# Linear attention and the third layer as two chains, and both MLPs of a sequence in one place

**Trace summary.** The page is one execution under the profiler, slowest core; times in us unless marked ns, Lnnn a source line. Parts: engine busy times, 40 slices in busy tenths (PEclk is TensorE's granted clock), DMA queues, the critical chain, the costliest instruction groups (busy, mean ns, idle before and its releaser), DMA issues.

```text
span 4620.9 us, 58737 instructions
## 1 busy us (share of the span) xinstructions
PE 4110.3 (89%) x22492; PEld 3339.5 (72%) x22492; DVE 2276.4 (49%) x5516; ACT 2078.1 (45%) x5255; POOL 566.5 (12%) x806
## 2 busy tenths in 40 slices
PE   6888999899989989999989999989998999999886
PEld 5677777777777777777777777777777777777774
DVE  3455445544445554546454455454455544454542
ACT  3444444444444444444444444444444444444422
POOL 0011111111111011111011111011111111110111
PEclk9999999999999999999999999999999999999987
DMA  4000000000000000000000000000000000000000
GB/s 167 12 4 14 14 14 10 11 7 14 14 14 10 10 8 14 14 10 14 10 8 14 14 10 13 5 14 14 14 10 12 6 14 14 14 10 10 5 10 6
DMA packets 33430, 69.56 MB, mean 15 GB/s; under 512 B 4192, under 2 KB 12384, under 8 KB 32384
## 3 DMA queue, kind: packets, MB, share of 16 engines
q1 hardware_dynamic: 33152, 65.81, 4.7%
HBM read 57.31 MB, written 8.49 MB: 14 GB/s over the span
## 4 chain that ended last, share of the span: by engine, by line
PE 70%; DVE 20%; ACT 6%; issue 2%; POOL 1%; DMA 0%; SPq 0%; DVEq 0%; POOLq 0%
PE ps_b L420 9%; PE ps_m L420 6%; PE ps_m L412 6%; PE ps_t L485 6%; PE ps_s L465 6%; PE ps_b L412 5%; PE ps_b L429 5%; PE ps_p L412 5%; PE ps_t L404 4%; PE ps_m L429 4%; DVE probs L1062 3%; PE ps_b L404 3%; PE ps_p L451 3%; PE ps_m L578 2%; DVE neg_max L1054 2%
## 5 line engine op out<-in xcount | busy, mean ns | idle before, releaser
L787 ACT ACTIVATE probs_t<-ps_t 128x512 f32<-128x512 f32 x512 | 306.1, 598 | 887.9 <-PE ps_t L404 887.9
L781 ACT ACTIVATE probs<-ps_s,neg_max 128x256 f32<-128x256 f32 x1024 | 476.8, 474 | 439.2 <-DVE neg_max L1054 438.7
L1054 DVE TENSOR_REDUCE neg_max<-ps_s 128x2 f32<-128x512 f32 x512 | 351.1, 686 | 471.3 <-PE ps_s L465 471.3
L451 PE MATMUL ps_p<-ha,w_wqkv 128*128 128x256 f32 x2048 | 489.3, 382 | 3.7 <-ACT ha L764 2.3
L1062 DVE TENSOR_SCALAR probs<-probs,row_rec 128x256 f32<-128x256 f32 x1024 | 461.3, 492 | 18.2
L451 PEld LDWEIGHTS ps_p<-ha,w_wqkv 128*128 128x128 f32 x2048 | 370.8, 191 | 47.5 <-ACT ha L764 2.9
L404 PE MATMUL ps_b<-masks,tmp_back 128*128 128x128 f32 x768 | 147.2, 323 | 258.8 <-DVE tmp_back L1031 159.6
L465 PE MATMUL ps_s<-qk 64*128 64x256 f32 x2048 | 313.7, 427 | 53.7 <-ACT qk L776 52.0
L465 PEld LDWEIGHTS ps_s<-qk 64*128 64x128 f32 x2048 | 194.3, 206 | 192.4 <-issue 105.1
L485 PE MATMUL ps_t<-probs_t,v 128*64 128x256 f32 x2048 | 329.3, 450 | 0.0
L404 PE MATMUL ps_t<-masks,probs 128*128 128x128 f32 x2048 | 322.2, 280 | 7.3 <-issue 2.5
(11 more groups left out here) (197 smaller groups left out, 7374.3 us busy)
## 6 DMA issues: line engine op xcount, KB each, us to landing
adj<-in_adj SPq DMA_DIRECT2D x32, 440.0 KB, 4.4
xa<-in_x SPq DMA_DIRECT2D x32, 256.0 KB, 2.7
mod_rows<-mod_rows_scratch SPq DMA_DIRECT2D x32, 256.0 KB, 3.7
out<-tmp_back SPq DMA_DIRECT2D x32, 256.0 KB, 2.1
w_w<-in_w SPq DMA_DIRECT2D x4, 1024.0 KB, 11.0
g_msa<-mod_rows_scratch SPq DMA_DIRECT2D x32, 128.0 KB, 2.9
cond_row<-in_cond SPq DMA_DIRECT2D x32, 128.0 KB, 3.4
tmp<-in_w_mod SPq DMA_DIRECT2D x13, 256.0 KB, 2.8
```

Source lines behind the costliest of these rows:

```text
L451: last = mm(bank_p[:, c, :], w["wqkv"][:, kk, c * INNER + k * P:c * INNER + k * P + P], ha[:, kk, :], start=(kk == 0), stop=(kk == 1))
L781: last = go(probs[:, hd % 2, tt, :], ps_s[:, hd % 2, tt * TOK:(tt + 1) * TOK], ACT.Exp, bias=neg_max[:, hd % 4, tt:tt + 1], accum_out=row_ ...
L787: go(probs_t[:, hd % 2], ps_t[:].rearrange("p (a b) -> p a b", a=2), ACT.Copy).then_inc(probs_copied, 1)
L1054: V.tensor_reduce(neg_max[:, hd % 4, :], ps_s[:, hd % 2, :].rearrange("p (a b) -> p a b", a=2), AX.X, ALU.max, negate=True).then_inc(max_r ...
```

**Timings so far.**

- median of three runs: 4627.02 us (4624.61 to 4634.73)
- the profiled execution's own time: 4622.96 us
- its span in the profile: 4620.9 us
- TensorE (PE) busy: 4110.3 us, 89%
- VectorE (DVE) busy: 2276.4 us, 49%
- ScalarE (ACT) busy: 2078.1 us, 45%
- GpSimd (POOL) busy: 566.5 us, 12%
- chain of work that ended last: PE 70%, DVE 20%, ACT 6%, issue 2%, POOL 1%

**Task.**

```python
def _L0_cond_ref(x, c, W_mod, b_mod, W_qkv, W_out, b_out, W1, b1, W2, b2):
    ...
    mod = jax.nn.silu(c) @ W_mod + b_mod
    sh_msa, sc_msa, g_msa, sh_mlp, sc_mlp, g_mlp = jnp.split(mod, 6, axis=-1)
    x = x + g_msa * _attention(_modulate(_layernorm(x), sh_msa, sc_msa), W_qkv, W_out, b_out)
    x = x + g_mlp * _ff(_modulate(_layernorm(x), sh_mlp, sc_mlp), W1, b1, W2, b2)
    return x

def _L1_cond_ref(...):                      # graph attention, 16 heads, 20 keys, two directions
    ...
    rel = jax.nn.relu(output)
    return exp_v + rel

def _L2_cond_ref(...):                      # linear attention, 16 heads of 16
    xn = layer_norm(x, norm_g, norm_b)
    q = (xn @ Wq + bq).reshape(B, T, H, dh)
    k = (xn @ Wk + bk).reshape(B, T, H, dh)
    v = (xn @ Wv + bv).reshape(B, T, H, dh)
    q = jax.nn.softmax(q, axis=-1)
    k = jax.nn.softmax(k, axis=1)
    ctx = jnp.einsum('bnhd,bnhl->bhdl', k, v)
    y = jnp.einsum('bnhd,bhdl->bnhl', q, ctx).reshape(B, T, D)
    ...
    h = layer_norm(y, sn_g, sn_b) * (1.0 + scale) + shift
    h = jax.nn.silu(h) @ out_W + out_b
    return x + gate_msa * h

def _L3_cond_ref(...):                      # one-head attention and an MLP
    h = film(rmsnorm(x, norm1_w), cond, film1_w, film1_b)
    ...
    x = x_in + (out @ proj_w + proj_b)
    x_in = x
    h = film(rmsnorm(x, norm2_w), cond, film2_w, film2_b)
    h = jax.nn.gelu(h @ mlp_w1 + mlp_b1, approximate=False) @ mlp_w2 + mlp_b2
    return x_in + h
```

**Modification.** The back part is split into "lin" (linear attention) and "l3" (third layer), each with its own counting semaphores, tiles, statistics and normalised features. The steps get other places: the first norm of the linear attention goes from places 5 and 6 to place 1 (of the next body's work, where `x3` is complete), its products spread over places 2 to 11; the third layer's second part runs from place 15 over the border of the body to place 3; all sixteen up and down products of the two MLPs stand in place 4. Places 5 and 6 keep no product beside those of the front. Copies of columns into `cols_a`, `cols_mid` and `cols_back` are left out (ScalarE reads `col_table` itself), the gated bias rows are multiplied as one row instead of two copies, and the residuals are added in place in `x3` and `x_back`. The third layer's output product goes to the other PSUM bank, and two waits between the chains guard the shared banks.

```diff
 STEPS = {
-    (1, "A"): (("end", "proj3"), ("mid", "attn_proj")),
-    (2, "A"): (("end", "z4"),),
-    (2, "C"): (("mid", "z0"), ("end", "norm_t4"), ("end", "xr6")),
-    (3, "C"): (("mid", "norm_t0"), ("mid", "xr2")),
-    (4, "C"): (("end", "up3_0"), ("mid", "up0"), ("end", "up3_1"), ("end", "down3_0"), ("mid", "up1"), ("mid", "down0"),
-               ("end", "down3_1"), ("mid", "down1")),
-    (5, "C"): (("end", "up3_2"), ("mid", "up2"), ("end", "up3_3"), ("end", "down3_2"), ("mid", "up3"), ("mid", "down2"),
-               ("end", "down3"), ("back", "stats1"), ("mid", "down")),
-    (6, "A"): (("back", "z1"),),
-    (6, "C"): (("back", "norm_t1"), ("mid", "x2_t"), ("back", "xr4")),
-    (7, "A"): (("back", "lin_q"), ("back", "lin_k")),
-    (7, "C"): (("mid", "self_feat"),),
-    (8, "A"): (("back", "lin_v"), ("back", "lin_k_t")),
-    (8, "C"): (("mid", "self_t"), ("back", "lin_q_t"), ("back", "lin_ctx")),
-    (9, "A"): (("mid", "gat_kvw"), ("mid", "gat_k")),
-    (9, "C"): (("back", "lin_y"),),
-    (10, "A"): (("back", "z2"),),
-    (10, "C"): (("back", "norm_t2"),),
+    (1, "A"): (("lin", "stats1"), ("lin", "z1"), ("end", "o3"), ("mid", "attn_proj")),
+    (1, "C"): (("lin", "norm_t1"),),
+    (2, "A"): (("end", "proj3"),),
+    (2, "C"): (("mid", "z0"), ("lin", "lin_k")),
+    (3, "A"): (("end", "z4"), ("lin", "lin_kexp")),
+    (3, "C"): (("mid", "norm_t0"), ("end", "norm_t4"), ("lin", "lin_q"), ("mid", "xr2"), ("end", "xr6")),
+    (4, "A"): (("end", "up3_0"), ("mid", "up0")),
+    (4, "C"): (("end", "up3_1"), ("end", "down3_0"), ("mid", "up1"), ("mid", "down0"), ("end", "up3_2"), ("end", "down3_1"),
+               ("mid", "up2"), ("mid", "down1"), ("end", "up3_3"), ("end", "down3_2"), ("mid", "up3"), ("mid", "down2"),
+               ("end", "down3"), ("mid", "down")),
+    (5, "A"): (("lin", "lin_qexp"),),
+    (7, "A"): (("lin", "lin_v"), ("lin", "lin_k_t"), ("lin", "xr4")),
+    (7, "C"): (("mid", "x2_t"),),
+    (8, "A"): (("lin", "lin_q_t"), ("lin", "lin_ctx")),
+    (8, "C"): (("mid", "self_feat"),),
+    (9, "A"): (("lin", "lin_y"),),
+    (9, "C"): (("mid", "self_t"),),
+    (10, "A"): (("mid", "gat_kvw"), ("mid", "gat_k"), ("lin", "z2")),
+    (10, "C"): (("lin", "norm_t2"),),
     (11, "A"): (("mid", "gat_q0"), ("mid", "gat_q1")),
-    (11, "C"): (("back", "lin_out"),),
-    (12, "A"): (("back", "z3"), ("mid", "gat_s0")),
-    (13, "A"): (("back", "norm_t3"), ("mid", "gat_s1"), ("back", "xr5")),
-    (13, "C"): (("back", "q3"), ("back", "k3")),
+    (11, "C"): (("lin", "lin_out"),),
+    (12, "A"): (("l3", "z3"), ("mid", "gat_s0")),
+    (13, "A"): (("l3", "norm_t3"), ("mid", "gat_s1"), ("l3", "xr5")),
+    (13, "C"): (("l3", "q3"), ("l3", "k3")),
     (14, "A"): (("mid", "gat_e00"), ("mid", "gat_e01")),
-    (14, "C"): (("back", "v3"), ("back", "s3")),
-    (15, "A"): (("mid", "gat_o0"), ("mid", "gat_e10"), ("back", "p3_n")),
-    (15, "C"): (("back", "p3_t"),),
-    (16, "A"): (("mid", "gat_e11"),),
-    (16, "C"): (("back", "o3"),),
+    (14, "C"): (("l3", "v3"), ("l3", "s3")),
+    (15, "A"): (("mid", "gat_o0"), ("mid", "gat_e10")),
+    (15, "C"): (("l3", "p3_n"),),
+    (16, "A"): (("mid", "gat_e11"), ("l3", "p3_t")),
     (17, "A"): (("mid", "gat_o1"),),
 }
...
+                def lin_k():
+                    pe.wait_ge(act_lin, A("norm_h1"))
+                    return to_features(back(1), h_lin, w["w_lk"])
 
                 def lin_q():
-                    pe.wait_ge(act_back, A("norm_h1"))
-                    return to_tokens(back(1), h_back, w["w_lq"])
-
-                def lin_k():
-                    return to_features(back(0), h_back, w["w_lk"])
+                    pe.wait_ge(act_lin, A("lin_kexp"))
+                    return to_tokens(back(1), h_lin, w["w_lq"])
 
                 def lin_v():
-                    pe.wait_ge(dve_back, D("lin_qb"))
-                    return to_tokens(back(1), h_back, w["w_lv"])
+                    return to_tokens(back(1), h_lin, w["w_lv"])
 
...
                 def lin_k_t():
-                    pe.wait_ge(act_back, A("lin_kexp"))
+                    if b > 0:
+                        pe.wait_ge(dve_l3, count_at(DVE_L3, "out", b - 1))
...
 
                 def proj3():
-                    pe.wait_ge(act_back, A("o3_c"))
-                    return to_tokens(back(1), tile_b(3), w["w_p3"])
+                    pe.wait_ge(act_l3, A("o3_c"))
+                    return to_tokens(back(0), tile_l3(1), w["w_p3"])
...
                 def up(j):
                     def run():
-                        pe.wait_ge(act_back, A("norm_h4") if j == 0 else A(f"gelu3_{j - 1}"))
-                        return to_features(back(1), h_back, w["w1_3"], first=j * 256)
+                        pe.wait_ge(act_l3, A("norm_h4") if j == 0 else A(f"gelu3_{j - 1}"))
+                        if j == 0 and b + 1 < BATCH:
+                            pe.wait_ge(dve_lin, count_at(DVE_LIN, "lin_qb", b + 1))
+                        return to_features(back(1), h_l3, w["w1_3"], first=j * 256)
...
             def prelude_z(i):
 
                 if later(i):
-                    dve.wait_ge(ha_ready, i)
-                else:
-                    dve.wait_ge(setup_dve, SETUP_DVE)
-                V.tensor_copy(cols_a[:], col_table[:, i, 0, :, :]).then_inc(cols_a_ready, 1)
+                    dve.wait_ge(za_turned, i)
                 dve.wait_ge(rstd_a_ready, i + 1)
...
 
                 def attn_proj():
-                    dve.wait_ge(act_mid, b * len(ACT_MID) + 1)
-                    V.tensor_copy(cols_mid[:], col_table[:, b, 1, :, :]).then_inc(dve_mid, 1)
-                    dve.wait_ge(dve_mid, D("cols0"))
                     dve.wait_ge(gate_in, 16 * b + 16)
                     dve.wait_ge(pe_mid, PE("attn_proj"))
...
                             dve.wait_ge(dve_mid, D("gat_acc1"))
-                            if later(b):
-                                dve.wait_ge(dve_back, step_at(DVE_BACK, "z1", b - 1))
-                                dve.wait_ge(pool_back, step_at(POOL_BACK, "xr4", b - 1))
                             V.scalar_tensor_tensor(x3[:], tile(5), 0.0, x_mid[:], ALU.max, ALU.add).then_inc(dve_mid, 1)
...
 
                 def stats1():
-                    dve.wait_ge(act_back, b * len(ACT_BACK) + 1)
-                    V.tensor_copy(cols_back[:], col_table[:, b, 2:5, :, :]).then_inc(dve_back, 1)
-                    dve.wait_ge(dve_back, D("cols2"))
                     dve.wait_ge(dve_mid, step_at(DVE_MID, "x3", b))
...
+                    tt_(x_back[:], x_back[:], x3[:], ALU.add).then_inc(dve_lin, 1)
+                    dve.wait_ge(dve_lin, D("x4"))
+                    stats_l3(3, b)
...
+                    dve.wait_ge(pool_l3, PO("xr5"))
+                    dve.wait_ge(pe_l3, PE("proj3"))
+                    tt_(x_back[:], back(0), x_back[:], ALU.add).then_inc(dve_l3, 1)
+                    dve.wait_ge(dve_l3, D("x5"))
+                    stats_l3(4, b)
...
-                G.tensor_tensor(x_resid[:], per_tile(g_msa[:]), per_tile(row("b_out")), ALU.mult).then_inc(gated_row_ready, 1)
+                G.tensor_tensor(gated_front[:], g_msa[:], row("b_out"), ALU.mult).then_inc(gated_row_ready, 1)
                 pool.wait_ge(gated_row_ready, i + 1)
-                G.tensor_tensor(x_resid[:], xa[:], x_resid[:], ALU.add).then_inc(resid_ready, 1)
+                G.tensor_tensor(x_resid[:], xa[:], per_tile(gated_front[:]), ALU.add).then_inc(resid_ready, 1)
...
+                    G.tensor_tensor(gated_lin[:], cond_row[:], row("out_b"), ALU.mult).then_inc(pool_lin, 1)
+                    pool.wait_ge(pool_lin, PO("gob"))
+                    G.tensor_tensor(x3[:], x3[:], per_tile(gated_lin[:]), ALU.add).then_inc(pool_lin, 1)
```

More of the change, by code:

```diff
@@ L206, in build @@
         adj_v = sb("adj_v", [P, 3, 2 * TT * NONGT])
-        cols_mid = sb("cols_mid", [P, 2, DC])
+        gated_front, gated_mid, gated_lin = (sb("gated_" + n, [P, DIM]) for n in ("front", "mid", "lin"))
         small_mid = sb("small_mid", [P, 3, 2 * 16])
@@ L297, in later, with run_steps @@
             return not isinstance(i, int) or i > 0
-        def run_steps(place, position, mids, backs, ends):
-            parts = {"mid": mids, "back": backs, "end": ends}
+        def run_steps(place, position, parts):
             for part, name in STEPS.get((place, position), ()):
@@ L614, in lin_k_t @@
                 def lin_k_t():
-                    pe.wait_ge(act_back, A("lin_kexp"))
+                    if b > 0:
+                        pe.wait_ge(dve_l3, count_at(DVE_L3, "out", b - 1))
                     for c in range(DC):
                         for tt in range(TT):
-                            last = nc.tensor.transpose(back(0)[:, tt, c * P:(c + 1) * P], tile_b(2)[:, c, tt * P:(tt + 1) * P], ident)
+                            last = nc.tensor.transpose(back(0)[:, tt, c * P:(c + 1) * P], tile_lin(2)[:, c, tt * P:(tt + 1) * P], ident)
@@ L619, in lin_k_t @@
```

(185 more changed lines are left out.)

326 lines of the change are left out of this document (151 added, 175 removed).

**Predicted.** The prediction took TensorE, busy for 89% of the span, to bound the kernel. Waits removed, slow matmuls saved and new waits summed as 302 + 80 - 210, about 170 us less: 4455 us, range 4365 to 4570.

**After the run.** New time over old: 0.9528, so faster.

| | before | after |
|---|---|---|
| median | 4627.7 us | 4410.09 us |
| span of the profiled execution | 4620.9 us | 4405.4 us |
| TensorE busy, matmuls | 4110.3 us, 22492 | 4000.1 us, 22492 |
| TensorE idle (span less busy) | 510.6 us | 405.3 us |
| mean granted clock, share of full | 0.955 | 0.982 |

The ratio is 0.9528, with a 95% interval of 0.9512 to 0.9545: 217.6 us less. Of the 215.5 us by which the spans differ, 105.3 us are idle time of TensorE. The other 110.2 us are busy time of the same 22492 matmuls, which ran at a higher mean clock.

The account below looks back on a forecast made before the run.

Parts of the forecast that it names:

- the waits that go: Waits at normalised tiles (159.6 and 88.8 us) and a gelu (53.5 us), covered by other products: 302 us less.
- The gelu wait: TensorE's wait at a gelu of the second MLP, 1.6 us a sequence, 53.5 us in all, to be taken away.
- the wait for the third layer's scaled features: Wait of the third layer's first product, 2.7 us a sequence, 86.4 us in all; said to stay, as its neighbours stay.
- the new waits: Waits at the places behind the MLPs, graph attention's keys and norms: 6 to 7 us a sequence, some 200 us in all.
- The bare stretch behind the MLPs: Places 5 and 6, with nothing left to cover VectorE's residual chain: about 2 us a sequence of new wait.
- the keys of the graph attention: New wait of 2 us a sequence, as the keys now follow their transpose with one head between.
- the norms and what follows them: New waits of 2 to 3 us a sequence at norms that stand behind longer VectorE queues.
- the slow matmuls: Matmuls that run slower after a wait that goes; an estimated 60 to 100 us saved with those waits.
- 1.5 us for a long wait: Estimated cost of slow matmuls behind one long wait: eight weighting matmuls (1.98 against 1.08 us) with their neighbours.
- 3.7 us for the residual chain behind the MLPs: Time read from the start of VectorE's residual chain after the MLPs to the exponent it releases.
- The mechanism for the one place: Up and down products of two MLPs put between a gelu and its user take away the gelu's 53.5 us wait.
- The other side: Head's maximum, exponent and scaling exposed twice at places 5 and 6: 13 us a sequence back, about 4660 us; slower: 0.09.

**Why the prediction was right, and what it had wrong.**

The forecast was 4455 us (4365 to 4570), faster; measured were 4410 us, 217.6 us less than before, with a ratio of 0.9528 (0.9512 to 0.9545).

**The main cause.** TensorE bounds the kernel and waited at a few places in every body. The new places of the steps shortened these waits, and half of the gain comes by way of a higher clock. About 107 of the 217.6 us have a source that the forecast did not name: with both MLPs in one place ScalarE exchanges its function tables twice in a body instead of four times, and TensorE waited behind these exchanges.

- The new code with all steps in the old places took 4625.2 us, ratio 0.9993 (0.9984 to 1.0002): lighter code off the bounding engine gave nothing that can be told from zero.
- With the chains in their new places and the MLPs still in two places the kernel took 4539.6 us: 86 us from the chains.
- Both MLPs in one place gave the remaining 129.5 us. With a plain copy instead of gelu, which needs no exchange of function tables, one place took 4341.4 us and two places 4363.5 us, 22 us apart: about 107 of the 129.5 us are the two table loads that a second place costs in each body.
- Of the 215.5 us between the spans, 105.3 us are idle time and 110.2 us are the same 22492 matmuls at a higher clock. With three of the waits of the kernel before filled with matmuls that nothing needs, and nothing else changed, the kernel took 4522.5 us, 108 us less.

**Right: the waits that go.** The forecast said that the waits for normalised tiles and for a gelu, 302 us in all, would be covered. They fell to 14.4, 17.4 and 26.1 us, so 244 us went, 58 us less than forecast. The gelu wait was halved, not removed: in the first of these products a table load still stands between the up product and its gelu (0.77 us a body). Of the 31.8 us left at the norms, 26.4 us lie in the last 190 us of the run, in which the pipeline empties. The forecast had said that the wait for the third layer's scaled features stays; it went from 86.4 to 85.5 us.

**Mis-sized: the new waits.** Forecast were 6 to 7 us a body, 210 us in the sum; the new and longer waits add up to 38.2 + 31.3 + 23.1 + 22.7 + 14.5 + 20 = 150 us (for `kv_rep`, `probs_t`, `tmp_lin`, `probs`, `tmp_lin` at another product, and `qk`). The bare stretch behind the MLPs costs 0.73 + 1.03 + 0.81 = 2.6 us a body in three short waits (2 us were forecast), the keys of the graph attention 1.2 us (2 us), the norms and what follows them 0.2 + 0.8 + 0.4 us (2 to 3 us). Some 24 of the 150 us are again table loads: with a plain copy instead of gelu the wait for `probs_t` was 7.4 us in the whole run instead of 31.3. Timeline of TensorE of the kernel after, behind the MLPs:

```profile
2126.56 0.63 PE L407 MATMUL ps_t<-masks,probs 128*128 128x128 f32 x4 [0.73 <-DVE probs L1090]
...
2129.94 1.08 PE L488 MATMUL ps_t<-probs_t,v 128*64 128x256 f32 x8 [1.03 <-ACT probs_t L807]
2131.84 1.14 PE L468 MATMUL ps_s<-qk 64*128 64x256 f32 x8 [0.81 <-ACT qk L796]
```

**Mis-sized, and tied to the wrong waits: the slow matmuls.** They were put at 60 to 100 us, behind the waits that go; the matmuls gave 110.2 us. The forecast's own 1.5 us for a long wait would have made 144 us of three such waits in 32 sequences, so the 60 to 100 us do not follow from it. Nor does every wait have slow matmuls behind it. The forecast read that eight weighting matmuls took 1.98 us behind a wait and 1.08 us elsewhere, but its row of 1.08 us stands behind a wait too, that of the linear attention's first norm. And behind the wait for the scaled features, which stayed, eight matmuls took 3.48 us before and 1.99 us after (the kernel before, with the first matmuls behind the norm's wait at full speed, then the kernel after):

```profile
2085.74 0.66 PE L404 MATMUL ps_b<-masks,tmp_back 128*128 128x128 f32 x4 [2.33 <-DVE tmp_back L1031]
...
2138.39 3.48 PE L420 MATMUL ps_b<-h_back,w_w_q 128*128 128x256 f32 x8 [2.75 <-ACT h_back L764]
```

```profile
2044.40 1.99 PE L423 MATMUL ps_b<-h_l,w_w_q 128*128 128x256 f32 x8 [2.76 <-ACT h_l L785]
```

So a part of the gain in clock came without its wait going. In a body of the kernel before the slow matmuls cost 4.6 us (126.8 against 122.2 us at a clock of 1.00); the kernel after still loses 1.6 us in every second body (123.8 us at 0.99). What decides whether the clock falls behind a wait stays open. The Trainium skill ("TensorE: Matmul & The Clock Gate", What's actually happening) says that activity releases a throttle that is the default; the filled waits agree, with a clock of 1.00 instead of 0.96 in a body.

**Missed: the function tables.** The forecast put the gelu wait down to too few products in between and did not see the table loads. They are rows of ScalarE of 1283 ns each, 130 before and 68 after, and hold most of the larger part of the gain. One stands, at 2082.34 us, in the very stretch from which the forecast took its 3.7 us for the residual chain behind the MLPs; it held nothing up there, as the exponent waited 1.46 us longer for VectorE. The mechanism for the one place (products between a gelu and its user) was incomplete: with two places the waits stay because between two groups of gelus one head's exponents stand, each change of function costs a load, and in that window ScalarE is on the path. The Trainium skill ("ScalarE: Activation LUTs", Table sets: the hidden batching unit) advises doing all calls of one set before the next; the runs agree, with 107 us. The Trainium skill ("ScalarE: Activation LUTs", What ACT_TABLE_LOAD costs) gives 1283 ns for a load and some 1.38 us for a drain beside it. The load of 1283 ns is the trace's number too, but no such drain shows: in the kernel with the MLPs in two places 1.3 us pass from the end of the activation ahead of a load to the start of the one behind it (2051.23 to 2052.55 us).

**Luck.** The sum of the forecast was 172 us less. The waits that go gave 58 us less than their 302, the new ones took 60 us less than their 210, and the clock gave 30 us more than its 80; the first two errors cancel by chance. That makes 204 us; the other 14 us are small waits outside these lists and the difference between the profiled runs and the medians. The time came out 45 us below the likeliest case and inside the range.

**The other side.** The forecast's strongest case against itself was that the two places behind the MLPs, which keep no product to cover the heads' work, would cost 13 us a body and bring the time to about 4660 us. It did not come: the three waits there are 2.6 us. The first three groups of matmuls of the heads behind the MLPs (2123.09 to 2125.17 us) ran without a wait.

What stays open: the 22 us that one place gives beyond the tables were not split further, and how the 86 us of the chains divide between the linear attention and the third layer was not tried. Nor was the one place tried with the chains in their old places. The kernel with two places also has an exponent of 0.62 us ahead of its second gelus that the kernel before did not have there (a wait of 2.23 instead of 1.72 us), so the shares of 86 and 129.5 us hold for these places, taken in this order.

**What to carry to other kernels.**

Price a wait of the bounding engine twice: as idle time, and as what the matmuls behind it lose in clock, but read for each wait whether the matmuls behind it are slow at all. Read the table loads of ScalarE as rows of their own, and put activations of one function in one place when an in-order engine waits for them. Making engines lighter that did not bound gained nothing by itself here; ask which step the waiting engine could do meanwhile.

**What the runs showed of the hardware.**

Short waits cost clock here: in a steady body of the kernel before no wait of TensorE was longer than 2.8 us, and yet in the stretch after one of 2.53 us the granted clock was 0.61, a mixture of the two levels, 1.2 and 2.4 GHz. Useless matmuls in three of the waits made the kernel 108 us faster. The stretch, from about the wait's end, and the one behind it:

```profile
2114.40:2118.80 4.40, 4.23 (x20) 2.32 (x20) 1.50 (x5) 2.34 (x5) 0.00 (x0) 0.61 0.00 0
2118.80:2124.00 5.20, 5.20 (x28) 4.64 (x27) 0.69 (x1) 3.19 (x9) 0.00 (x0) 1.00 0.02 3
```

Not every wait does it: behind one of 2.33 us, 29 us earlier in the same body, the clock was 1.00 (2086 to 2092 us). The same wait of 2.75 us had eight matmuls of 3.48 us behind it in the kernel before and of 1.99 us in the kernel after. A float32 call of `matmul` shows as two matmuls of 0.22 us: ten calls that fill a wait showed as 20, 4.48 us in all.
